# The last group of heads run batch by batch in an attention's second half, with output tiles and the next norm among the last items

### Which function is being tuned?

```python
def _cross_attention(q_in, kv_in, wq, bq, wk, bk, wv, bv, wo, bo, bias_k, bias_v):
    # H = 16 heads of K = 128
    qh = (q_in @ wq + bq).reshape(b, q_len, H, K)
    kh = (kv_in @ wk + bk).reshape(b, t, H, K)
    vh = (kv_in @ wv + bv).reshape(b, t, H, K)
    kh = concatenate([kh, bias_k]); vh = concatenate([vh, bias_v])   # one learned key and value more
    weights = softmax(einsum('bqhk,bthk->bhqt', qh, kh) / sqrt(K))
    ctx = einsum('bhqt,bthk->bqhk', weights, vh).reshape(b, q_len, H * K)
    return ctx @ wo + bo
x = x + _cross_attention(layer_norm(x), xf_1, ...)   # 1a
x = x + _cross_attention(layer_norm(x), xf_2, ...)   # 1b
h = layer_norm(x)
return x + gelu(h @ w_fc1 + b_fc1) @ w_fc2 + b_fc2
```

### Which lines change?

In the last round heads 2 and 3 alternate batch by batch, and their key and query tiles come in an order to match. Output tiles stand at other items (0 to 7 at items 7, 8, 9, 10, 11, 13, 15, 16, instead of 7, 8, 10, 11, 14, 15, 16, 16). TensorE turns the first half of the next norm at item 15 and not behind item 16, and GpSimd makes its deviations at item 14 and not 15. At the entry of an attention, TensorE turns the second half of the norm behind the third leading tile and not ahead of it.

```diff
--- before.py
+++ after.py
@@ -215,16 +215,24 @@
         OUT_AT = {7: [0], 8: [1], 10: [2], 11: [3], 14: [4], 15: [5], 16: [6, 7]}
         KQ_AT = {n: 5 + n for n in range(ITEMS - GROUP - 1)}
         KQ_AT.update({ITEMS - GROUP + k: NKQ + k for k in range(LEAD)})
-        KQ_DONE = {tile: k + 1 for k, tile in enumerate(KQ_TILES)}
+        HEAD_MAJOR = [(j, b) for j in range(GROUP) for b in range(B)]
+        ITEM_ORDER = {False: HEAD_MAJOR,
+                      True: HEAD_MAJOR[:2 * B] + [(j, b) for b in range(B) for j in (2, 3)]}
+        ITEM_AT = {last: {item: n for n, item in enumerate(ITEM_ORDER[last])} for last in (False, True)}
+        LAST_KQ = [("k", 2, 0), ("q", 2, 0), ("k", 3, 0), ("q", 3, 0), ("k", 2, 1), ("q", 2, 1), ("k", 3, 1), ("q", 3, 1)]
+        KQ_ORDER = {False: KQ_TILES, True: KQ_TILES[:2 * GROUP] + LAST_KQ}
+        KQ_DONE = {last: {tile: k + 1 for k, tile in enumerate(KQ_ORDER[last])} for last in (False, True)}
+        LAST_OUT_AT = {7: [0], 8: [1], 9: [2], 10: [3], 11: [4], 13: [5], 15: [6], 16: [7]}
 
         def plan(last):
 
             values = [("v", t, 0) for t in range(NT)]
-            tiles = KQ_TILES[:LEAD] + values[:2] + KQ_TILES[LEAD:4] + values[2:] + KQ_TILES[4:5]
+            order, outs = KQ_ORDER[last], LAST_OUT_AT if last else OUT_AT
+            tiles = order[:LEAD] + values[:2] + order[LEAD:4] + values[2:] + order[4:5]
             ahead, by_item = range(LEAD, len(tiles)), {}
             for n in range(ITEMS + 1):
-                more = [KQ_TILES[KQ_AT[n]]] if n in KQ_AT and not (last and n >= ITEMS - GROUP) else []
-                more += [("o", o, 0) for o in OUT_AT.get(n, ())]
+                more = [order[KQ_AT[n]]] if n in KQ_AT and not (last and n >= ITEMS - GROUP) else []
+                more += [("o", o, 0) for o in outs.get(n, ())]
                 by_item[n] = range(len(tiles), len(tiles) + len(more))
                 tiles += more
             return tiles, ahead, by_item, {tile: k + 1 for k, tile in enumerate(tiles)}
@@ -384,17 +392,17 @@
                         v_lo_tile(it, t)
                     normalise(A, 1, it * ITEMS, S)
                     split_lo(g + 1, 0)
+                    learn_at = {0: 1, 4: 2, 5: 3} if last else {0: 1, 4: 2, 8: 3, 12: 4}
                     for n in range(ITEMS + (1 if last else 2)):
-                        j, b = divmod(n, B)
                         if 0 < n < ITEMS - 1:
                             normalise(A, n + 1, it * ITEMS, S)
                         for u in SPLIT_AT.get(n - 1, ()):
                             split_lo(g + 1, u)
-                        if b == 0 and j < (GROUP - 1 if last else GROUP):
-                            learned_key(it, j + 1)
+                        if n in learn_at:
+                            learned_key(it, learn_at[n])
                         if last and name == "1a" and n in (5, 9):
                             value_row(1, (5, 9).index(n), xn[:, :, :].rearrange("p t d -> p (t d)"))
-                        if last and n == ITEMS - 1:
+                        if last and n == ITEMS - 2:
                             deviations(norm, 0)
 
                 learned_key(0, 0)
@@ -611,7 +619,7 @@
 
                     def context(m):
 
-                        j, b = divmod(m, B)
+                        j, b = ITEM_ORDER[last][m]
                         if j < 2:
                             act.wait_ge(A.proj, it * NTILE + LEAD + SEED)
                         else:
@@ -878,10 +886,10 @@
                 norm = 2 + s
                 vr = vrow[:, :, :].rearrange("p k w -> p (k w)")
 
-                def kq_tile(it, t, tile):
+                def kq_tile(it, t, tile, last):
 
                     w, j, half = tile
-                    dve.wait_ge(A.kq_hi, it * NKQ + KQ_DONE[tile] + SEED)
+                    dve.wait_ge(A.kq_hi, it * NKQ + KQ_DONE[last][tile] + SEED)
                     bias = cols[:, ds(it * GROUP + (_COLS[w + name][0] + j), 1)]
                     if w == "k":
                         out = kt_lo[:, j % 2, 2 * half:2 * half + 2, 0:S]
@@ -931,7 +939,7 @@
                             if k == 6:
                                 reciprocals(A, 1, first)
                         else:
-                            kq_tile(it, t, tiles[t])
+                            kq_tile(it, t, tiles[t], last)
                         if w == "v" and k % 2 == 0 and k > 0:
                             odd_values_lo(k - 1)
                     for n in range(ITEMS + 1):
@@ -969,7 +977,7 @@
                     if half:
                         norm_lo(norm, 1)
                     for t in range(2 * half, min(LEAD, 2 * half + 2)):
-                        kq_tile(0, t, KQ_TILES[t])
+                        kq_tile(0, t, KQ_TILES[t], False)
                 dve.wait_ge(vrow_ready, 2 * (s + 1))
                 dve.wait_ge(LN[norm].biased, NT)
                 rounds(dve, g0, body)
@@ -1208,11 +1216,11 @@
                         elif before[0] == "o":
                             pe.wait_ge(A.acc, it * OUTS + (before[1] + 1) + SEED)
                         else:
-                            pe.wait_ge(A.kq_lo, it * NKQ + KQ_DONE[before] + SEED)
+                            pe.wait_ge(A.kq_lo, it * NKQ + KQ_DONE[last_round][before] + SEED)
                         if w == "o":
 
                             pair, b = divmod(j, B)
-                            pe.wait_ge(A.cx_lo, first + (2 * pair + 1) * B + b + 1 + SEED)
+                            pe.wait_ge(A.cx_lo, first + ITEM_AT[last_round][2 * pair + 1, b] + 1 + SEED)
                             if b == 0:
                                 pe.wait_ge(w_lo_ready, g * UNITS + (O_UNIT[pair] + 1))
                             for q in range(QC):
@@ -1235,10 +1243,10 @@
                             kq_tile(g, it, t, tiles[t])
 
                     def scores(n):
-                        j, b = divmod(n, B)
+                        j, b = ITEM_ORDER[last_round][n]
                         if n == 0:
                             pe.wait_ge(LN[norm].h32, 2 * DC)
-                        pe.wait_ge(A.kq_lo, it * NKQ + KQ_DONE[("q", j, b // 2)] + SEED)
+                        pe.wait_ge(A.kq_lo, it * NKQ + KQ_DONE[last_round]["q", j, b // 2] + SEED)
                         if b == 0:
                             pe.wait_ge(A.learned, it * 2 * GROUP + 2 * j + 2 + SEED)
                         pe.wait_ge(A.exp, first + (n - 1) + SEED)
@@ -1251,7 +1259,7 @@
 
                     def context(m):
 
-                        j, b = divmod(m, B)
+                        j, b = ITEM_ORDER[last_round][m]
                         if j == 0:
                             pe.wait_ge(A.v_lo, it * (NT // 2) + b + 1 + SEED)
                             pe.wait_ge(A.v_lo_odd, it * (NT // 2) + b + 1 + SEED)
@@ -1283,17 +1291,16 @@
                         for t in by_item[n]:
                             if tiles[t][0] == "o":
                                 tile(t)
-                    if last_round:
-                        layer_norm(norm + 1, 0)
+                        if last_round and n == ITEMS - 1:
+                            layer_norm(norm + 1, 0)
 
                 if norm > 2:
                     pe.wait_ge(ATT["1a"].acc, NGROUP * OUTS + SEED)
                 for t in range(LEAD):
-                    if t == 2:
-                        layer_norm(norm, 1)
                     if t >= 2:
                         pe.wait_ge(A.kq_lo, (t - 1) + SEED)
                     kq_tile(g0, 0, t, KQ_TILES[t])
+                layer_norm(norm, 1)
                 rounds(pe, g0, body)
 
             attention1(ATT["1a"], ROUND_L1A, 2)
```

### What did one profiled run look like?

One profiled execution on the slowest core, in us unless ns is written; L12 is line 12 of the kernel. 1 busy time (PEld: TensorE's weight loads), 2 busy tenths in 40 slices (PEclk: granted clock), 3 DMA queues, 4 the chain that ended last, 5 costly groups with the idle time before them and its releaser, 6 DMA issues.

```text
span 978.2 us, 18884 instructions
## 1 busy us (share of the span) xinstructions
PE 911.0 (93%) x5768; PEld 802.9 (82%) x5768; DVE 669.5 (68%) x1292; ACT 590.5 (60%) x1492; POOL 401.9 (41%) x638
## 2 busy tenths in 40 slices
PE   3799999997979999999999997999999999999698
PEld 2588788886868998898898896789889889889687
DVE  5546777778656776766776777676677677677754
ACT  3446667675246765865765764676476576577432
POOL 4633333465164434434434645343443353362510
PEclk9959999997989999999999998999999999999899
DMA  7100000010020000000101300000010010010001
GB/s 280 55 1 1 0 0 0 0 45 33 11 87 12 34 25 29 33 15 27 43 11 33 130 12 33 12 34 22 22 43 11 32 43 11 33 44 2 1 3 41
DMA packets 16102, 31.87 MB, mean 33 GB/s; under 512 B 1585, under 2 KB 3890, under 8 KB 15538
## 3 DMA queue, kind: packets, MB, share of 16 engines
q1 hardware_dynamic: 15474, 27.03, 8.0%
q10 hardware_dynamic: 576, 4.19, 1.1%
HBM read 30.17 MB, written 1.05 MB: 32 GB/s over the span
## 4 chain that ended last, share of the span: by engine, by line
PE 78%; DVE 12%; ACT 5%; issue 4%; POOL 1%; DMA 0%; SPq 0%; ACTq 0%; DVEq 0%; POOLq 0%
PE ps_proj L987 13%; PE ps_proj L988 13%; PE ps_proj L989 13%; PE ps_score L987 7%; PE ps_trans L1015 6%; PE ps_score L988 5%; PE ps_score L989 5%; PE ps_score L1015 3%; PE ps_ctx L987 3%; ACT probs L476 2%; PE ps_ctx L988 2%; PE ps_ctx L989 2%; DVE pt_lo L944 2%; PE ps_ctx L1107 2%; DVE xn L698 2%
## 5 line engine op out<-in xcount | busy, mean ns | idle before, releaser
L351 POOL TENSOR_SCALAR probs<-probs,rden 128x256 f32<-128x256 f32 x384 | 180.4, 483 | 341.0 <-DVE rden L719 340.6
L476 ACT ACTIVATE probs<-ps_score,nmax 128x257 f32<-128x257 f32 (+1 forms) x384 | 177.9, 472 | 28.2 <-DVE nmax L713 28.2
L713 DVE TENSOR_REDUCE nmax<-ps_score 128x2 f32<-128x514 f32 (+1 forms) x192 | 131.2, 684 | 26.1 <-PE ps_score L989 24.9
L322 POOL TENSOR_TENSOR w_lo<-w_raw,w_hi 128x512 fp32r<-128x512 f32 x88 | 114.3, 1303 | 63.3 <-ACT w_hi L455 63.3
L944 DVE TENSOR_TENSOR pt_lo<-ps_trans,pt_hi 128x512 fp32r<-128x512 f32 x128 | 87.3, 682 | 5.3 <-ACT pt_hi L643 5.3
L643 ACT ACTIVATE pt_hi<-ps_trans 128x512 fp32r<-128x512 f32 x128 | 77.0, 602 | 20.7 <-PE ps_trans L1015 20.7
L1015 PE MATMUL ps_trans<-ident,probs 128*128 128x128 f32 x512 | 78.1, 275 | 11.5 <-DVE pt_lo L944 11.3
L987 PE MATMUL ps_proj<-ht_hi,w_lo 128*128 128x512 f32 x192 | 79.5, 414 | 7.0 <-issue 6.9
L987 PE MATMUL ps_score<-kt_hi,qt_lo 128*128 128x258 f32 x256 | 81.4, 318 | 0.0
L894 DVE SCALAR_TENSOR_TENSOR kt_lo<-ps_proj,cols,kt_hi 128x512 fp32r<-128x512 f32 x64 | 47.9, 751 | 44.3 <-ACT kt_hi L606 43.7
L621 ACT ACTIVATE cx_hi<-ps_ctx,cols 128x256 fp32r<-128x256 f32 x128 | 60.9, 476 | 28.3 <-PE ps_ctx L989 24.1
(11 more groups left out here) (131 smaller groups left out, 2727.5 us busy)
## 6 DMA issues: line engine op xcount, KB each, us to landing
w_raw<-in_weights SPq DMA_DIRECT2D x88, 256.0 KB, 2.7
vrow<-in_vrows ACTq DMA_DIRECT2D x2, 1024.0 KB, 7.1
x_sb<-in_x SPq DMA_DIRECT2D x1, 1024.0 KB, 5.3
ct_raw<-in_ctxt SPq DMA_DIRECT2D x1, 1024.0 KB, 7.0
vtmp<-in_vrows ACTq DMA_DIRECT2D x1, 1024.0 KB, 11.2
xn<-in_vrows ACTq DMA_DIRECT2D x1, 1024.0 KB, 8.5
out<-x_sb SPq DMA_DIRECT2D x2, 512.0 KB, 2.9
rows<-in_rows SPq DMA_DIRECT2D x1, 640.0 KB, 9.9
```

The costliest lines, as they stand in the source:

```text
L322: nc.gpsimd.tensor_tensor(w_lo[:, c:c + UNIT], w_raw[:, u % RING, :], w_hi[:, c:c + UNIT].bitcast(f32), ALU.subtract).then_inc(w_lo_ready, 1)
L351: last = nc.gpsimd.tensor_scalar(e, e, rden[:, n % LIVE, c:c + 1], 1.0, ALU.mult, ALU.mult)
L476: last = nc.scalar.activation(probs[:, n % LIVE, c, 0:width], score_banks(n, width)[:, c, :], ACT.Exp, bias=nmax[:, n % LIVE, c:c + 1], ac ...
L713: nc.vector.tensor_reduce(nmax[:, n % LIVE, :], score_banks(n, width), AX.X, ALU.max, negate=True)\
```

### How long did it take before?

| | |
|---|---|
| median of 3 runs | 979.55 us |
| span of the profiled execution | 978.2 us |
| TensorE (PE) busy | 911.0 us, 93% |
| VectorE (DVE) busy | 669.5 us, 68% |
| ScalarE (ACT) busy | 590.5 us, 60% |
| GpSimd (POOL) busy | 401.9 us, 41% |
| 596 to 616 us (1a ends, 1b begins): PE busy, granted clock | 13.75 us of 20, 0.83 |
| 914 to 936 us (1b ends, the MLP begins): PE busy, granted clock | 15.64 us of 22, 0.84 |
| 570 to 585 us (items in the last round of 1a): PE busy, granted clock | 15.00 us of 15, 1.00 |

### What was expected?

Not TensorE but the chain in which VectorE, ScalarE and TensorE hand one another the next norm was taken as the limit where the change acts. Sum: 979.55 + 5 + 4 - 1 = 987.5 us, range 979.5 to 994.

### Faster or slower?

New time over old: 1.0252, so slower.

The kernel became slower: 1004.35 us in the median of 4 runs (1001.63 to 1010.62) against 978.97 us before (4 runs, 978.32 to 980.4). The ratio is 1.0252, 95% interval 1.0209 to 1.0294. The profiled execution had a span of 999.8 us against 978.2, 21.6 us more, with the same 18884 instructions.

The account below looks back on a forecast made before the run.

Parts of the forecast that it names:

- Second half of the norm, 2.5 us later at each attention's end: End of both attentions: VectorE reaches the second half 2.5 us later, behind the last context and output tile; 5 us added.
- Query tile ahead of the second turn, 2 us at each entry: Entry of both attentions: the query tile waits for kt_lo to free its bank, delaying the second turn 2 us; 4 us added.
- One us given back in the items: Last rounds: output tiles 4 and 5 leaving the tail start the norm's chain hardly earlier; 1 us saved in all.

### Why was the prediction wrong?

The prediction said slower, by steps placed ahead of others in programs that run in order. The direction and the kind of mechanism were right; the size was not: 987.5 us was forecast (979.5 to 994) and 1004.35 us measured. The step that failed is the largest term of its sum, the second half of the norm at the end of each of the second block's attentions, 1a and 1b: 2.5 us were put down, and 9.05 and 8.0 us measured. Besides, one place in an engine's order and the clock were missing. Below, the turn is TensorE's transposing of one half of the norm, the first or the second; xn is the normalised half that VectorE writes for it; cx_lo is VectorE's part of an item's context, which the last output tile needs; the first pt_lo of a round, VectorE's part of the first item's transposed probabilities, marks where the round is under way.

The main cause of the loss is that steps of the next norm were put ahead of the last item's work, and a query tile ahead of the second turn, in engines that run in order. With both turns put back on TensorE, and nothing else, the kernel took 989.91 us instead of 1004.35: the ratio to before fell from 1.0252 to 1.0097, some three fifths of the loss. With xn also put back behind the last cx_lo on VectorE, it fell to 1.0059. With the split of a weight unit one item later too, 1.0026 was left; the new order of items and output tiles goes with this rest, and no run took it apart.

Point by point:

- Second half of the norm, 2.5 us later at each attention's end: the term was mis-sized by a factor of three to four. Measured from the last round's start, xn's second half came 9.05 us later in 1a and 8.0 us in 1b (949.60 against 925.93, less 15.67). Of the 9.05, 2.3 were there when xn's first half started. The other 6.8 lie between the halves of xn. The prediction had listed the steps that follow the turn, but its 2.5 us, given without a sum, have no room for them one behind the other. So they ran, from 605.30 to 616.69 us, and slowly: the turn took 1.97 us (1.11 before) and the last output tile 2.92 us (609.80 to 612.72) at the lower clock, where the tile ahead of it took 1.6 us at full clock (599.68 to 601.26). The second half's deviations, which GpSimd makes and which had run beside other work before, now closed the chain, with 0.53 and 1.35 us. With the first turn alone put back, the kernel took 1000.01 us, not clearly less than 1004.35: xn still stood ahead of the last cx_lo.
- Not in the prediction: xn's place on VectorE. The prediction saw that the normalisation still hangs on output tile 6, but not that this tile, now at item 15, brings xn (2.19 us) ahead of the last item's cx_lo, for which the last output tile waits. In the changed kernel the early turn covered this, as cx_lo was held up by it for longer (609.17, with xn's first half done at 605.24). With both turns already put back, that tile still waited 3.25 us for cx_lo in 1a, and moving xn behind that cx_lo took the kernel from 989.91 to 985.25 us, and in the traces the first turn came 3.8 and 2.9 us sooner.
- Query tile ahead of the second turn, 2 us at each entry: right in kind, too small by almost half. From the first block's last output, the second turn at the entry of 1a began 3.4 us later (12.37 us against 8.99), and the first pt_lo came 4.0 us later. The tile waited for kt_lo, VectorE's write that frees its bank, as forecast, but took 2.7 us (287.57 to 290.29) and not 1.4, again at the lower clock. At the entry of 1b the turn lost some 2.7 us more than xn's second half had (11.8, from 623.07 in the timeline, against 9.05). With this turn alone put back, the kernel took 996.25 us, and the entry of 1a 31.43 us, as before the change.
- One us given back in the items: wrong in sign. The last rounds ended 4.45 and 4.35 us late, and xn's first half started 2.3 and 2.2 us late. The prediction had seen that a weight unit's split on ScalarE would wait for a query tile; moved one item later, the split lost all of its 3.38 us of idle time, but only about 1.2 us of each lag. What the prediction did not see is the statistics of output tile 5 on VectorE, ahead of the reciprocal that the last item's softmax needs, with no projection tile at items 12 and 14, where TensorE waits 1.89 us: with the turns, xn and the split all put right, the last round and its tail in 1a still took 2.85 us more than before. That the statistics make this rest is read from the trace and not shown by a run.
- Not in the prediction at all: the clock. At the end of 1a TensorE stood idle for 4.0, 1.2, 0.9, 2.2 and 2.9 us between short pieces of work; the stretch from 616 to 636 us was granted 0.69 of the full clock, and the first products of 1b ran at 0.43 us each instead of 0.23. From the first steady tile of 1b (629.36, before 616.12) to the first pt_lo of 1b it took 18.71 us instead of 16.08, 2.6 us more; in all six kernels with a part of the change put back or moved it took 16.0 to 16.1 again.

The measured pieces, 4.0 at the entry of 1a, 14.4 from 1a's last round into 1b and 5.9 from 1b's last round to the end, make 24.3 us. The two profiled executions differ by 21.6 us, because this one of the change was 2.5 us ahead in the first block, which the change does not touch, and made up 0.2 us in the loop of 1b. Behind 1b the loss is smaller: the MLP's first product needs the first half alone and came 6.9 us late (948.69 against 926.11, less 15.67). Of these, 2.2 were there when xn's first half started; the rest came as VectorE's ht_lo of that half, at 947.33 us, stood behind the last cx_lo, addition and statistics. Of the 6.9 us, 1.0 us was made up later, with 0.83 of the clock granted in the MLP's first 10 us against 0.78 before.

### What carries over to other kernels?

In an engine that runs in order, a step that waits long belongs behind everything that is ready or will soon be ready and that others wait for. Moving a norm's first half earlier is no gain when its second half needs the very work that now stands behind it, and the check is to write out, for each engine, the order of the steps between the two halves. Price a chain of short steps at the end of a stage one behind the other and at the lower clock, as TensorE had it here: 1.97 us for a turn and 2.92 us for an output tile. When a step hangs on a tile (here xn on output tile 6), moving the tile moves the step too, in another engine's program.

### What did the runs show of the hardware?

The clock level in stretches that the change does not touch differed from execution to execution, and moved the time by several us. Up to the first block's last output the profiled executions took from 276.94 us (second turn back) to 285.22 us (both turns back). The stretch from 200 to 215 us of the kernel before, and then with both turns back (columns as above):

```profile
200.00:215.00 15.00, 14.48 (x101) 12.14 (x100) 12.37 (x32) 11.86 (x38) 10.75 (x18) 1.00 0.11 36
```

```profile
200.00:215.00 15.00, 14.79 (x74) 12.54 (x73) 10.00 (x27) 8.81 (x28) 6.91 (x13) 0.66 0.10 35
```

TensorE was busy in nearly all of both, yet one was granted full clock and the other 0.66, with 74 matmuls done instead of 101. That execution took 997.48 us; the other four of the same kernel took 988.83 to 991.14. From 200 to 202 us it still had full clock, and from 204 to 212 us 0.50, the lower level; between 186 and 204 us TensorE had no idle time of over 0.25 us. So one profiled execution misleads by some 7.6 us here, and the pieces above are counted between marks inside it. What lowered the clock there is left open.
